# Second feed-forward: the shared expert's down product moved ahead of the gather

**Profile.** One profiled execution on the slowest core, in us unless ns is written; L12 is line 12 of the kernel. 1 busy time (PEld: TensorE's weight loads), 2 busy tenths in 40 slices (PEclk: granted clock), 3 DMA queues, 4 the chain that ended last, 5 costly groups with the idle time before them and its releaser, 6 DMA issues.

```text
span 349.6 us, 5554 instructions; the slowest of 8 cores (342.6 to 349.6 us)
## 1 busy us (share of the span) xinstructions
PE 243.9 (70%) x1815; PEld 198.3 (57%) x1815; DVE 217.5 (62%) x1125; ACT 98.2 (28%) x288; POOL 26.7 (8%) x67
## 2 busy tenths in 40 slices
PE   5999999999999998989950000000451679899972
PEld 4856668899999775776940000000441158899851
DVE  0376753554443665383486999999998885433554
ACT  0467840422211887423233000000000001221560
POOL 2000001000005410101102000000000000001500
PEclk9999999999999999999885555555575557888996
DMA  7998999200007800000000000000100000000000
GB/s 186 277 317 279 294 333 304 60 0 2 0 2 209 273 1 2 1 2 0 3 2 13 18 4 0 1 1 6 26 11 0 0 1 2 0 1 2 0 3 8
DMA packets 11999, 23.09 MB, mean 66 GB/s; under 512 B 3385, under 2 KB 5569, under 8 KB 11586
## 3 DMA queue, kind: packets, MB, share of 16 engines
q1 hardware_dynamic: 11970, 22.73, 21.6%
HBM read 22.04 MB, written 0.07 MB: 63 GB/s over the span
## 4 chain that ended last, share of the span: by engine, by line
PE 52%; DVE 32%; issue 7%; ACT 4%; DMA 2%; POOL 2%; SPq 0%; POOLq 0%; DVEq 0%; ACTq 0%
PE bank L293 9%; PE bank L688 7%; DVE arena L1202 7%; DVE best L1198 6%; PE bank L353 6%; DVE best L1192 5%; PE bank L674 4%; PE bank L369 4%; DVE arena L1373 3%; PE bank L565 3%; PE bank L1476 3%; PE bank L1465 2%; PE bank L391 2%; ACT probs L446 2%; DMA arena<-w_wk 2%
## 5 line engine op out<-in xcount | busy, mean ns | idle before, releaser
L293 PE MATMUL bank<-ident 128*128 128x128 f32 x342 | 52.9, 317 | 71.7 <-DVE arena L1202 69.6
L293 PEld LDWEIGHTS bank<-ident 128*128 128x128 f32 x342 | 49.5, 229 | 73.3 <-issue 70.0
L353 PE MATMUL bank<-work 128*128 128x256 f32 (+1 forms) x160 | 31.8, 391 | 0.0
L1192 DVE TENSOR_TENSOR best<-arena 64x16 f32<-64x16 f32 x158 | 26.7, 169 | 7.9 <-DMA arena<-arena 2.1
L688 PE MATMUL bank<-xnT,arena 128*128 128x256 f32 x128 | 29.2, 381 | 0.6 <-DVE work L755 0.6
L1202 DVE TENSOR_TENSOR_SCAN arena<-best,arena 64x17 f32<-64x17 f32 x158 | 29.3, 185 | 0.1
L446 ACT ACTIVATE probs<-logit,nmx 128x256 f32<-128x256 f32 x48 | 24.0, 501 | 16.9 <-DVE nmx L487 16.9
L286 POOL TENSOR_TENSOR rstd<-ve,neghalf 128x2 f32<-128x2 f32 (+1 forms) x8 | 5.2, 646 | 278.1 <-DVE ve L277 278.1
L353 PEld LDWEIGHTS bank<-work 128*128 128x128 f32 (+1 forms) x160 | 23.0, 188 | 5.8 <-issue 2.9
L688 PEld LDWEIGHTS bank<-xnT,arena 128*128 128x128 f32 x128 | 23.7, 190 | 4.0 <-DVE work L755 1.0
L369 PE MATMUL bank<-ident,probs 128*128 128x128 f32 x160 | 22.6, 278 | 3.4 <-ACT probsT L456 1.7
(11 more groups left out here) (290 smaller groups left out, 408.8 us busy)
## 6 DMA issues: line engine op xcount, KB each, us to landing
arena<-w_g SPq DMA_DIRECT2D x1, 2176.0 KB, 12.8
arena<-w_u SPq DMA_DIRECT2D x1, 2176.0 KB, 18.2
arena<-w_d SPq DMA_DIRECT2D x1, 2176.0 KB, 22.7
arena<-w_w SPq DMA_DIRECT2D x1, 2048.0 KB, 18.3
arena<-w_gate SPq DMA_DIRECT2D x1, 1792.0 KB, 12.3
arena<-w_up SPq DMA_DIRECT2D x1, 1792.0 KB, 18.7
arena<-w_wk SPq DMA_DIRECT2D x1, 512.0 KB, 5.8
arena<-w_wq SPq DMA_DIRECT2D x1, 512.0 KB, 7.8
```

Of the source, the lines that this page charges most:

```text
L293: pe.matmul(bk[:, 0:P], ident[:, :], ident[:, :], start=True, stop=True)
L353: last = pe.matmul(scores_at[u % 4][:, n * S:(n + 1) * S], qh, kh, start=True, stop=True)
L1192: dve.tensor_tensor(best[:, s % 2, 1:BW], cost3[:, s, 1:BW], cost3[:, s, 0:W], ALU.min).then_inc(sm_["best_ready"], 1)
```

**Old kernel.**

| what | value |
|---|---|
| time, median of three runs | 351.55 us (350.23 to 364.09) |
| profiled execution, its own time | 351.39 us |
| span of its slowest core (core 6) | 349.6 us (cores: 342.6 to 349.6) |
| busy share of the span on core 6: PE, DVE, ACT, POOL | 70%, 62%, 28%, 8% |
| granted TensorE clock on core 6, 155 to 158 us and 158 to 162 us | 1.00, 1.00 |
| the same, 162 to 168 us and 168 to 178 us | 0.88, 0.81 |
| the same, 178 to 186 us and 186 to 192 us (PE busy 1.62 and 0.00 us) | 0.71, 0.50 |

**Reference program.**

```python
def _L1_ffn_ref(hidden_states, gate_w, Wg, Wu, Wd, Ws_g, Ws_u, Ws_d):
    b, s, d = hidden_states.shape
    e = gate_w.shape[0]
    cap = int(s * F_C / e)
    logits = jnp.einsum('bsd,ed->bse', hidden_states, gate_w)
    scores = jax.nn.softmax(logits, axis=-1).transpose(0, 2, 1)
    topk_w, topk_idx = jax.lax.top_k(scores, cap)
    x_tok = jnp.take_along_axis(hidden_states[:, None, :, :], topk_idx[..., None], axis=2)
    g = jnp.einsum('becd,efd->becf', x_tok, Wg)
    u = jnp.einsum('becd,efd->becf', x_tok, Wu)
    h = jax.nn.gelu(g, approximate=False) * u
    eo = jnp.einsum('becf,edf->becd', h, Wd) * topk_w[..., None]
    ...
    out = flat.reshape(b, s, d)
    gs = jnp.einsum('bsd,fd->bsf', hidden_states, Ws_g)
    us = jnp.einsum('bsd,fd->bsf', hidden_states, Ws_u)
    shared = jnp.einsum('bsf,df->bsd', jax.nn.gelu(gs, approximate=False) * us, Ws_d)
    return out + shared
```

**Modification.** The five warming matmuls behind the slot transposes go. In their place TensorE waits for the shared expert's hidden values and issues the four matmuls of the shared down product, token tile by token tile; they used to stand between the gate and up products of the routed experts and the transposes of their hidden values. The second token tile's `y_at` shares a PSUM bank with the slots, so those two matmuls wait until VectorE has copied the slots out. The wait for the shared hidden values behind the gather goes with it. On VectorE the slot copy increments `f1_slotT`, and VectorE waits for that count where it waited by a link before.

```diff
@@ -898,8 +898,14 @@
                 last = pe.transpose(bLN[:, 256 + t * E1:256 + (t + 1) * E1], sel[:, S + t * P:S + (t + 1) * P],
                                     ident[0:E1, 0:E1])
             last.then_inc(sm_["f1_slotT"], 1)
-            keep_warm(pe, bO[0], 5)
-
+
+            pe.wait_ge(sm_["f1_sh_hid"], 1)
+            for t in range(T):
+                if t:
+                    pe.wait_ge(sm_["f1_slotT"], 2)
+                for j in range(2):
+                    pe.matmul(y_at[t], hid[:, j * S + t * P:j * S + (t + 1) * P],
+                              f1d[:, (2 * E1 + j) * D:(2 * E1 + j + 1) * D], start=(j == 0), stop=False)
 
             for t in range(T):
                 pe.wait_ge(sm_["f1_oneh"], t + 1)
@@ -907,7 +913,6 @@
                                  start=(t == 0), stop=(t == T - 1))
             last.then_inc(sm_["f1_gath"], 1)
 
-            pe.wait_ge(sm_["f1_sh_hid"], 1)
             pe.wait_ge(sm_["f1_wone"], 1)
             for g in range(4):
                 for t in range(T):
@@ -924,11 +929,6 @@
                             last = pe.matmul(bk[r:r + CAP, g * F1:(g + 1) * F1], xgT[:, e * CAP:(e + 1) * CAP],
                                              wt[:, e * F1:(e + 1) * F1], start=True, stop=True)
                 last.then_inc(sm_["f1_gu"], 1)
-            for j in range(2):
-                for t in range(T):
-                    pe.matmul(y_at[t], hid[:, j * S + t * P:j * S + (t + 1) * P],
-                              f1d[:, (2 * E1 + j) * D:(2 * E1 + j + 1) * D], start=(j == 0), stop=False)
-
             pe.wait_ge(sm_["f1_wTc"], 1)
             for z in range(2):
                 pe.wait_ge(sm_["f1_hs"], z + 1)
@@ -1017,7 +1017,8 @@
             dve.tensor_tensor(hid[:, 0:512], sil[:, 0, :], bT[1][:, :], ALU.mult).then_inc(sm_["f1_sh_hid"], 1)
             dve.wait_ge(sm_["f1_slotT"], 1)
             dve.wait_ge(sm_["ld_f1"], 16 * 5)
-            link(dve.tensor_copy(slot[:, :], bLN[:, 256:256 + T * E1]))
+            dve.tensor_copy(slot[:, :], bLN[:, 256:256 + T * E1]).then_inc(sm_["f1_slotT"], 1)
+            dve.wait_ge(sm_["f1_slotT"], 2)
 
             o3, w3 = v3(oneh, CAP), v3(wone, CAP)
             for t in range(T):
```

**Estimate beforehand.** The prediction took TensorE as busy nearly all the time, with the chain of waits running through it. Its terms summed as +0.2 - 0.2 us, giving 351.2 us, no change, range 349.8 to 352.6 us.

**Effect.** Faster: a run takes 1.4% less time than it did.

The kernel after is faster by 1.4%: ratio 0.9862, 95% interval 0.9827 to 0.9898. (Four of the six timed executions of the kernel after, and one of the six of before, fell into a slower state of the chip near 364 us, so that its plain median is 364.24 us; every ratio, time and count of cores from here on leaves executions in that state, of 363 us or more, out.) Three executions of the kernel after took 345.1 to 345.4 us, where five of the kernel before took 349.2 to 351.6 us. The profiled execution of the kernel after took 345.32 us, and its slowest core's span is 343.5 us against 349.6 us.

A forecast was written before the change was run, and what follows sets the result against it.

The forecast's parts named there:

- The front: Ahead of the gather: the moved shared down product makes the gather and all that hangs on it 0.15 to 0.3 us later.
- The back: Behind the gate and up products: second half's transposes end sooner, limited by its gelu and multiplication; gain 0.15 to 0.2 us.
- nothing that can be measured: Sum for the whole kernel: +0.2 - 0.2 us, so 351.2 us, no change; within 2% given 0.95.
- a fall to 0.50 through the new idle gap: Behind the new TensorE rest: clock 0.50 for 0.81 over some 6 us, about 355 us; given little, slower by over 2% 0.03.

**Why the prediction was wrong.**

**The main cause.** The prediction was 351.2 us and no change; measured were 345.3 us and a gain of 1.4%. The gain is TensorE's granted clock. In the trace before, six of eight cores fell from 1.00 to 0.81 between 162 and 165 us, about 1 to 2.5 us behind the end of their gate and up products and with TensorE busy for at least 0.90 of each microsecond, and were at 0.81 again from 288 to 320 us; in the trace after all cores stood at 1.00 through 176 us and again from 288 to 320 us. Both are granted clocks as shares of 2.4 GHz; 0.81 is neither of the levels 1.2 GHz (0.50) and 2.4 GHz (1.00). The price of it can be read inside the kernel before: on core 6, with 0.81, the rest of the kernel behind this feed-forward took 179.5 us, on core 0, with 1.00, 174.1 us, and 175.0 us on the slowest core after. A record of the float32 matmuls of 128x128 in an untouched later stage took 309 ns at 0.81 and 277 ns at 1.00. And in further executions of the kernel before, it took 345.46 and 346.02 us in the two in which no core was at the lower clock (a mean below 0.83), and 349.8 to 350.7 us in the eleven others. The Trainium skill, TensorE: Matmul & The Clock Gate, section "Seeing it yourself", tells of a peak-current limiter that takes a whole die to 13/16 of the full clock. The level agrees, 0.81; "a whole die" does not: cores 0 and 1 stayed at 1.00 while cores 2 and 3 of the same die fell.

**The front: said to cost 0.15 to 0.3 us; it cost nothing.** The prediction let everything behind the gather come later by as much as the gather's start. Counted from the start of the slot search's last step on VectorE, the gather did start later by 0.15 us (at 2.06 us, before at 1.91 us). But its second token tile waits for VectorE's second one-hot tile, and its weights load at 2.49 us in both kernels. Here are these rows, core 6 of the kernel before (L906) and core 3 of the kernel after (L912), with the weights of the transposes that follow in the kernel after (L919):

```profile
157.10 0.19 PEld L906 LDWEIGHTS bank<-work,xn 128*128 128x128 f32 x1 [0.30 <-DVE work L1025]
```

```profile
156.52 0.19 PEld L912 LDWEIGHTS bank<-work,xn 128*128 128x128 f32 x1 [0.24 <-DVE work L1026]
...
157.78 0.86 PEld L919 LDWEIGHTS bank<-ident,work 128*128 128x128 f32 x8 [0.64 <-DVE work L1030]
```

Those transposes wait for VectorE's weighted one-hot, which ends at 3.70 us in both kernels (157.73 - 154.03 and 158.31 - 154.61). The gate and up products began at 4.78 us, against 4.84 us: none of the delay was left. The step that failed was to take the gather's start as the link that everything behind hangs on.

**The back: said to win 0.15 to 0.2 us; about that was won, but not by the link named.** The prediction let the second half's transposes end sooner, with the second half's gelu and multiplication as their limit. TensorE does rest for 0.85 us, and those transposes start at 163.91 us as the multiplication ends at 163.86 us. But at full clock the multiplication was their limit in the kernel before too: on its core 0 it ended at 9.88 us and the last transpose at 10.60 us, on core 3 of the kernel after at 9.83 and 10.54 us, counted as above. That is 0.06 us, and as much was there already at the gate and up products. The forecast was read off core 6, whose clock was already falling there: its transposes took 1.26 us, those of core 0 at full clock 1.18 us. What came free is another wait. The down products of the kernel before began only behind ScalarE's copy of the first half's transposed values (L987), as the weights of the down products (L950) and VectorE's copy of the second half (L1038) show on core 6:

```profile
165.36 2.05 PEld L950 LDWEIGHTS bank<-arena,work 128*32 128x32 f32 x64 [0.33 <-ACT work L987]
165.41 0.69 DVE L1038 COPY work<-bank 128x512 f32<-128x512 f32 x1 [0.91 <-ACT work L987]
```

The first half's transposes no longer stand behind the shared product, so this copy now ends at 9.65 us in place of 10.64 us on core 0 before, and the down products begin at 10.47 us, straight behind the transposes, in place of 10.70 us. At an equal clock the whole stretch from the slot search to the residual addition is 14.51 us against 14.74 us, the same gain of 0.23 us. So the size of this term came out right by luck. Where hardly a core loses its clock, the sum "nothing that can be measured" holds: on a second chip the ratio was 1.0005 (0.9992 to 1.0017).

**The step that decided it: the clock was taken as given.** The prediction priced everything at the clock of the trace before. Its only case with another clock was a fall to 0.50 through the new idle gap, giving about 355 us; that did not come. The case of 0.81 turning back into 1.00 was not priced at all, although two cores of the very trace showed it: cores 0 and 1 had spans of 344.2 and 342.6 us at mean clocks of 0.847 and 0.848, beside 346.8 to 349.6 us at 0.811 to 0.817.

**What of the change keeps the clock up: partly shown.** It is not that the warming products are gone. With them alone left out, 34 of 40 cores were at the lower clock, beside 46 of 104 of the kernel before on that chip, and the time was the same within its interval (1.0056, 0.9984 to 1.0127). With the shared product moved ahead and the warming products kept, it was 4 of 40, and the two of them that were traced kept full clock through 163 us and fell behind 300 us; the ratio was 0.9900 (0.9871 to 0.9929). Cores lost the clock in pairs, so the count of executions with any such core is the more careful one: 5 of 5 with the warming products left out, 2 of 5 with the product moved and these kept, 11 of 13 of the kernel before. So the earlier place of the shared product is what goes with the kept clock, on one chip and in few executions. Two readings of that stay open. One is the rest of 0.85 us that it leaves behind the gate and up products: filled by a repeat of the same four products, the lower clock came back in 5 of 8 executions, but only on 10 of 64 cores. A rest is not needed in every execution: in the traced one of that kernel nothing rested there and all eight cores kept 1.00, as cores 0 and 1 of the kernel before did. The other reading is the earlier work as such. Two more kernels might have parted them, one with the shared product moved behind both halves' transposes and one with the warming products kept and the shared products repeated. They ran on chips where the kernel before itself hardly lost its clock, so they could not. The kernel after itself was not run in the same group as the three kernels whose counts stand here, so its own 0 of 24 cores of the first comparison stands beside five executions of the kernel before, all of 349.2 to 351.6 us; that this difference is by the kernel and not by the moment is likely, not shown.

**How far the gain reaches.** It is a gain only where the kernel before loses its clock. On the chips of the later runs, 2 of 64 and 4 of 96 of its cores did, and the change was worth nothing that is clear of noise (1.0005, and 0.9959 with an interval of 0.9906 to 1.0013). On both the kernel after had none of 64 cores at the lower clock. It is not immune, though: in one further execution on the second chip its cores 0 to 3 had mean clocks of 0.811 to 0.826.

**What to carry to other kernels.**

Before pricing a change by durations from the slowest core, look at the clock of every core: when some cores run the same program at 1.00 and others at 0.81, the faster ones show what the program takes without that loss, here 5 us less, which is more than the order of work was worth (0.23 us). A timing gain that is a kept clock should be tried on more than one chip before it is believed. And a product may be moved at no cost to where TensorE waits for another engine anyway: here VectorE's one-hot tiles hid the later start of the gather. When a product leaves the chain, look also at what its place held up on other engines: here that was ScalarE's copy of the first half, and it made 0.17 of the 0.23 us.

**What was not expected of the hardware.**

The lower clock came to cores in pairs: 0 and 1, 2 and 3, 4 and 5, 6 and 7 had it or were free of it together in every execution counted here, in the trace before with 0 and 1 free and 2 and 3 not. How often it came differed between the chips: for one and the same kernel 46 of 104 cores on one chip, 2 of 64 and 4 of 96 on two others; whether by the chip or by the moment was not tried. And once lost in this feed-forward the clock was still 0.81 at 288 to 320 us, behind nearly 100 us in which TensorE had done little (on core 6, 15.88 us of work from 186 to 280 us, at a mean clock of 0.52). It came back to 1.00 with TensorE still busy: on core 6 it was 0.81 from 322 to 324 us and 1.00 from 324 to 326 us, with 2.00 us of matmuls in either stretch.
